# Two of eight exponent blocks of the initial state made on GpSimd, and its in-projections placed otherwise

## The chip, the cores and the metric

The kernel runs on the eight cores of one Trainium2 chip. Nothing passes between the cores. The metric is the device time of the slowest core in microseconds (us).

## What is computed

The input is [2, 4096, 512]. A Mamba layer with a residual and a layer norm is followed by a ternary feed-forward layer with residual and layer norm. Each core owns 1024 tokens of one batch row.

```python
xz = einsum('bld,ed->ble', hidden_states, in_proj_w); x, z = halves of xz      # 512 -> 2 x 1024
x = silu(causal conv of 4 taps over x + conv_b)
dt, Bm, Cm = split of einsum('bld,ed->ble', x, x_proj_w)                       # 64, 16, 16
dt = softplus(einsum('blr,dr->bld', dt, dt_proj_w) + dt_proj_b)
A = -exp(A_log)                                                                 # [1024, 16]
h_t = exp(dt_t * A) * h_(t-1) + dt_t * Bm_t * x_t;  y_t = sum_n h_t * Cm_t      # state [1024, 16]
y = (y + x * D) * silu(z);  out = einsum('ble,de->bld', y, out_proj_w)
x = layernorm(x + out);  x = layernorm(x + ffn(x))                              # W1, W2 quantised to -1, 0, 1
```

## The kernel before

A core needs the state h at the start of its own tokens. It computes that state from the up to 3072 tokens before them (masked where there are fewer), and all of the change lies in that part. The tokens before are taken backwards in time, so that the state is a weighted sum: the weight of token t is exp(A times the running sum r of dt between it and the core's first token), times dt*x and B. There are eight chunks (`PRE_CHUNKS`) of 384 tokens (`PRE_T`). A chunk has three blocks of 128 tokens, and a block has one group for each of the eight channel blocks i of 128 channels. So there are 192 groups g (`GROUPS`), 24 a chunk, and group g has i = g % 8.

For each group, with tokens on the partitions and 2048 columns (128 channels x 16 states):

- PE `make_arg` (L1949): four fp32 matmuls (eight records) multiply r of 32 channels with a diagonal matrix of A (`diag_a`, made once on GpSimd by `make_diag`, L851) into four PSUM banks `ARG`. The halves wait for the halves of the exponential of the group before.
- ACT `pre_exp` (L1181): two exponentials of 1024 columns from PSUM into `pre_p`, a ring of six slots (`P_RING`).
- DVE `pre_weigh` (L1540): pre_p times dt*x transposed, which PE `transpose_dtx` (L1936) makes for four groups at a time in PSUM.
- PE `sum_over_t` (L1963): every odd step, for two groups three steps back, 16 fp32 matmuls add the product with B (`pre_z`) into one PSUM bank.

Before that, each chunk m needs in turn: eight in-projections (`pre_in_proj`, L1881, "xz"), each read twice by ACT (`pre_take_xz`: L1110 into pre_x, L1116 into the ring pre_xz of three); three convolution taps for each block (`pre_conv`: even blocks on GpSimd, L865 and L868; odd ones on DVE, L1501); a silu on ACT with a table load before and behind (`pre_silu`, L1138, L995); the x projection (L1906), its transposes for B (L1916); eight dt projections (L1925), each read by ACT with Abs and Identity (L1162, L1163) and then Exp (L1165); the softplus out of rounding (DVE L1511), lift (DVE L1514, max(dt, 0) + e), logarithm (ACT L1173), excess (GpSimd L874) and sum (DVE L1521); dt*x (GpSimd L881); and the running sum r (`pre_scan`, DVE L1529). The ring pre_e has three slots (`E_RING`), so ACT takes dt of a block only when the sum three blocks earlier is done. In the main loop all gemms of these kinds go through one PSUM bank (`GEMM_BANK`), each waiting until ACT has read the one before.

The order is written out by hand. Every engine runs the same loop `for s in range(GROUPS)`, and dictionaries say what stands at step s besides the group itself. `when(m, ahead, u)` is step u of the chunk `ahead` chunks before m:

```python
XZ_STEP = steps(2, 2, 4)      # in-projection i of chunk m at u = 4 + 2i, two chunks ahead
DT_STEP = steps(1, 1, 5)      # dt projection i at u = 5 + 2i, one chunk ahead
ROUND_STEP, LN_STEP, EXCESS_STEP = steps(1, 1, 6), steps(1, 1, 8), steps(1, 1, 8)
SUM_STEP, DTX_STEP, SCAN_STEP = steps(1, 1, 10), steps(1, 1, 11), steps(1, 1, 13)
```

The silu of chunk m stands at u=21 two chunks ahead, after what else ACT does there. Chunks 0 and 1 are projected in a preamble ahead of the loop, with four banks. In the sixth loop chunk and the seventh the in-projections are the last of the tokens before and those of the core's own first 512 tokens (`own_in_proj`, L1895, "own x"); the eighth has none. After the 192 groups the state goes to `carry` and the core scans its own two chunks, which use `bb` (rows of B, loaded by SP at L618), and then runs the feed-forward part.

## Time and profile before

| | us |
|---|---|
| median of three runs | 1578.46 (1575.56 to 1589.7) |
| the profiled execution: time / span of the slowest core | 1578.51 / 1576.3 |
| spans of the eight cores | 1563.8 to 1576.3 |
| busy in the span: PE, DVE, ACT, POOL | 1363.5, 1234.3, 1036.7, 770.5 |
| initial state / the core's own scan / feed-forward | to about 936 / to about 1400 / to the end |

In the profile PE is TensorE, DVE VectorE, ACT ScalarE, POOL GpSimd and SP the engine that issues the DMAs. A row of a timeline gives the start and the duration in us, the engine, the line, the output and inputs, the number of instructions merged (x), and in brackets the idle time before and what ended it. A row of busy time by stage gives the window, its length, the busy us and instructions of PE, PE's weight loads, DVE, ACT and POOL, the granted clock of TensorE (1.00 is 2.4 GHz), the DMA share and GB/s.

### The profile page before, as it was taken

Reading aid. Unit: us, or ns where it says so; the run is one execution under the profiler, and the core shown is the slowest. Engines: PE = TensorE matmul, PEld = TensorE weight load, DVE = VectorE, ACT = ScalarE, POOL = GpSimd, SP = SyncE. Lnnn points to the kernel's source line nnn. Section 1 sums busy time; section 2 is a strip of 40 time slices with the busy share of each in tenths; the row PEclk is TensorE's granted clock in tenths of the full one; section 3 lists DMA queues with packets and bytes.
Section 4 is the critical chain, followed back from the end, with each engine's and each line's share of the span. In section 5 each row is a group of like instructions: output and inputs, shape, how many; then the busy total and the mean of one; then the engine's idle time right before and its main releaser. Section 6 shows DMA issues by size and latency. Waiting matters only on the chain.

```text
span 1576.3 us, 22905 instructions; the slowest of 8 cores (1563.8 to 1576.3 us)
## 1 busy us (share of the span) xinstructions
PE 1363.5 (86%) x8516; PEld 735.7 (47%) x8516; DVE 1234.3 (78%) x1166; ACT 1036.7 (66%) x1664; POOL 770.5 (49%) x676
## 2 busy tenths in 40 slices
PE   6839989899898998999989866799979778869997
PEld 3314434344343443433333324566556556555875
DVE  1277978979789698797996658999889999876554
ACT  2447777767677676776785547789887687851221
POOL 5983615527246254461120018987799788650000
PEclk9959999899899998998989878999989899989999
DMA  4200101100011010010000004333245353220101
GB/s 119 82 20 21 55 7 34 35 21 28 28 34 42 14 35 8 28 54 7 28 8 28 1 25 123 103 118 114 68 123 167 119 166 102 88 87 0 54 2 52
DMA packets 48124, 88.59 MB, mean 56 GB/s; under 512 B 6192, under 2 KB 10416, under 8 KB 47504
## 3 DMA queue, kind: packets, MB, share of 16 engines
q1 hardware_dynamic: 48016, 87.15, 18.3%
q8 instruction: 68, 1.11, 0.3%
q14 instruction: 40, 0.33, 0.1%
HBM read 82.87 MB, written 4.26 MB: 55 GB/s over the span
## 4 chain that ended last, share of the span: by engine, by line
PE 52%; DVE 16%; POOL 11%; ACT 11%; issue 9%; DMA 1%; SPq 0%; DVEq 0%; ACTq 0%; POOLq 0%
PE psum L1963 11%; PE psum L1949 11%; DVE h L1403 7%; PE psum L1881 7%; POOL dbu L958 6%; PE psum L2092 4%; PE psum L2105 4%; ACT pre_p L1181 3%; PE psum L1906 3%; PE psum L1925 2%; POOL pre_tmp L865 2%; PE psum L1758 2%; PE psum L1794 1%; ACT ch L1025 1%; PE psum L1895 1%
## 5 line engine op out<-in xcount | busy, mean ns | idle before, releaser
L1540 DVE TENSOR_TENSOR pre_p<-pre_p,psum 128x2048 f32<-128x2048 f32 x192 | 437.8, 2281 | 145.0 <-ACT pre_p L1181 144.2
L1181 ACT ACTIVATE pre_p<-psum 128x1024 f32<-128x1024 f32 x384 | 373.1, 1023 | 131.0 <-PE psum L1949 129.7
L1403 DVE TENSOR_TENSOR_SCAN h<-psum,carry,dbu 128x512 f32<-128x512 f32 x256 | 314.8, 1268 | 36.0 <-ACT psum L1012 17.5
L958 POOL TENSOR_TENSOR dbu<-dtx,bb 128x1024 f32<-128x1024 f32 x128 | 304.6, 2380 | 68.6 <-DVE dtx L1600 66.5
L1949 PE MATMUL psum<-diag_a,pre_r 32*128 32x512 f32 x1536 | 259.9, 681 | 48.3 <-ACT pre_p L1181 48.3
L1811 PE MATMUL psum<-ident,h 128*128 128x128 f32 x1024 | 165.6, 294 | 82.4 <-ACT ch L1025 56.4
L1012 ACT ACTIVATE psum<-dt,aneg 128x512 f32<-128x512 f32 x256 | 180.2, 706 | 68.3 <-DVE h L1403 61.7
L1963 PE MATMUL psum<-pre_p,pre_z 128*32 128x256 f32 x3072 | 216.5, 430 | 0.1
L1881 PE MATMUL psum<-pre_xt,win 128*128 128x387 f32 x512 | 185.3, 505 | 23.8 <-DMA wdt<-w_dt 13.7
L1025 ACT ACTIVATE ch<-psum,ct 128x256 f32<-128x256 f32 x416 | 176.1, 486 | 21.2 <-PE psum L1811 20.9
L1811 PEld LDWEIGHTS psum<-ident,h 128*128 128x128 f32 x1024 | 124.8, 150 | 139.8 <-DVE h L1403 48.4
L874 POOL TENSOR_TENSOR pre_e<-pre_e,pre_rounded 128x384 f32<-128x384 f32 x64 | 72.3, 1130 | 220.6 <-ACT pre_e L1173 220.6
L865 POOL TENSOR_SCALAR pre_tmp<-pre_xz,cw 128x384 f32<-128x384 f32 x96 | 127.5, 1328 | 102.8 <-ACT pre_x L1110 79.8
L1963 PEld LDWEIGHTS psum<-pre_p,pre_z 128*32 128x32 f32 x3072 | 98.3, 121 | 133.5 <-issue 75.6
L1881 PEld LDWEIGHTS psum<-pre_xt,win 128*128 128x128 f32 x512 | 93.3, 192 | 123.1 <-issue 37.1
L1949 PEld LDWEIGHTS psum<-diag_a,pre_r 32*128 32x128 f32 x1536 | 74.9, 193 | 157.5 <-issue 128.0
L881 POOL TENSOR_TENSOR pre_x<-pre_x,pre_r 128x384 f32<-128x384 f32 x64 | 63.8, 997 | 111.3 <-DVE pre_r L1521 111.3
L1817 PE MATMUL psum<-ident,ch 128*128 128x128 f32 x832 | 116.2, 286 | 1.5 <-DVE x L1430 1.5
L1817 PEld LDWEIGHTS psum<-ident,ch 128*128 128x128 f32 x832 | 103.0, 149 | 25.1 <-issue 22.1
L868 POOL TENSOR_TENSOR pre_x<-pre_x,pre_tmp 128x384 f32<-128x384 f32 x96 | 103.8, 1082 | 8.0
L1758 PE MATMUL psum<-xt,win 128*128 128x512 f32 x192 | 97.1, 613 | 3.1 <-ACT z L1081 3.0
L1321 ACT ACTIVATE hr<-psum,b1c 128x512 f32<-128x512 f32 x32 | 22.1, 689 | 112.1 <-PE psum L2092 112.1
(133 smaller groups left out, 1750.3 us busy)
## 6 DMA issues: line engine op xcount, KB each, us to landing
bb<-b_rows SPq DMA_DIRECT2D x128, 256.0 KB, 3.7
win<-w_in SPq DMA_DIRECT2D x96, 256.0 KB, 2.6
raw<-w SPq DMA_DIRECT2D x8, 1024.0 KB, 8.0
pre_xt<-x_pre SPq DMA_DIRECT2D x8, 774.0 KB, 6.3
wout<-w_out SPq DMA_DIRECT2D x8, 256.0 KB, 3.8
xres<-x_tm SPq DMA_DIRECT2D x2, 1024.0 KB, 7.5
x<-xres SPq DMA_DIRECT2D x2, 1024.0 KB, 6.1
xr<-x SPq DMA_DIRECT2D x2, 1024.0 KB, 5.3
```

Source lines behind the costliest of these rows:

```text
L865: nc.gpsimd.tensor_scalar(pre_tmp[:, :], pre_xz[b % XZ_RING][:, back:back + PRE_T], cw[:, i, KC - 1 - back:KC - back], None, ALU.mult).the ...
L958: nc.gpsimd.tensor_tensor(dbu[:, u % 2, :, :], dtx[:, pair(q), :], bb[:, u % BB_RING:u % BB_RING + 1, :].to_broadcast([P, 2, TC]), ALU.mul ...
L1012: nc.scalar.activation(DA[j][:, :], dt[:, c.par, i, :], ACT.Exp, scale=aneg[:, i, n:n + 1])\
L1025: ins = nc.scalar.activation(ch[:, b % 2, tb, :], HT[k][:, tb % 2, :], ACT.Copy, scale=ct[:, c.par, tb, n:n + 1])
L1181: nc.scalar.activation(to, ARG_HALF[half], ACT.Exp).then_inc(exp_done, 1)
L1403: nc.vector.tensor_tensor_scan(h[:, H_SLOT[u], j, :], DA[j][:, :], dbu[:, u % 2, j, :], carry[:, c.par, n, i:i + 1], ALU.mult, ALU.add).th ...
L1540: nc.vector.tensor_tensor(weights, weights, dtx_t.unsqueeze(2).broadcast_to([P, 4, NS, ROWS]), ALU.mult)\
L1811: ins = nc.tensor.transpose(HT[k][:, tb % 2, j * P:(j + 1) * P], h[:, H_SLOT[u], j, tb * P:(tb + 1) * P], ident[:, :])
L1817: return nc.tensor.matmul(Y[j][:, tb * P:(tb + 1) * P], src, ident[:, :], start=begins and tb == 0, stop=False, is_transpose=True, skip_gr ...
L1881: ins = nc.tensor.matmul(bank[:, 0:PRE_T + HALO], win[:, b % 2, k, :], pre_xt[m % 2][:, k, :], start=(k == 0), stop=(k == KM - 1))
L1949: ins = nc.tensor.matmul(ARG[part][:, :], pre_r[m % 2][rows, i, blk * P:(blk + 1) * P], diag_a[rows, i, :, :].rearrange("p n c -> p (n c)" ...
L1963: ins = nc.tensor.matmul(ACC[n % 4 * ROWS:(n % 4 + 1) * ROWS, 0:2 * P], pre_z[:, b % 2, n, column:column + ROWS], pre_p[:, slot:slot + 2, ...
```

## The change

- For i = 3 and 7 the exponent is no longer made by PE. PE transposes r of these two blocks once a chunk (`transpose_r`, three transposes each; at u=20 and u=22 of the chunk before), ACT copies it (`take_rt`), and GpSimd multiplies it with rows of exp(A_log) laid out over all partitions (`pool_arg`, one product of 2048 columns a group, issued three steps ahead, straight into pre_p). ACT takes the exponential in place with scale -1. The rows come by two broadcast DMAs of 1 MB and get their exp on ACT ahead of the first silu; one of them lies where bb is, so SP loads bb only after the last product.
- The dt chain runs in the order 0, 1, 2, 3, 7, 4, 5, 6.
- In-projections of a middle chunk stand at u = -3, -1, 6, 8, 10, 12, 16, 18 (so the first two are at u=21 and 23 of the loop chunk before) instead of 4, 6, ..., 18; those of chunk 2 and of the own x at -1, 6, 8, 10, 12, 14, 16, 18. The first one of chunk 2 is in the preamble. The convolution follows one step later.
- The two halves of the x projection stand at u = 2 and 3 (before 0 and 2), ACT's copies one step later.
- The convolutions of blocks 0, 2, 4 are GpSimd's, the other five DVE's (before four and four). The lift goes from DVE to GpSimd as a plain add, since ACT takes dt with Relu.

```diff
-XZ_STEP = steps(2, 2, 4)
-CONV_STEP = steps(2, 2, 5)
+BY_POOL_ARG = (3, 7)
+BY_PE_ARG = [i for i in range(NB) if i not in BY_POOL_ARG]
+DT_ORDER = [0, 1, 2, 3, 7, 4, 5, 6]
+DT_POS = {i: n for n, i in enumerate(DT_ORDER)}
+CONV_BY_POOL = (0, 2, 4)
+CONV_BY_DVE = tuple(i for i in range(NB) if i not in CONV_BY_POOL)
+POOL_AHEAD = 3
+def xz_slots(m):
+    first = (-3, -1, 6, 8, 10, 12, 16, 18) if 2 < m < OWN else (-1, 6, 8, 10, 12, 14, 16, 18)
+    return {when(m, 2, u): (m, i) for i, u in enumerate(first) if when(m, 2, u) >= 0}
+XZ_STEP = {s: step for m in range(2, OWN) for s, step in xz_slots(m).items()}
+OWN_X_STEP = {s: i for s, (_, i) in xz_slots(OWN).items()}
+CONV_STEP = {s + 1: step for s, step in XZ_STEP.items()}
...
-XD_STEP = {when(m, 1, u): (m, parts) for m in range(1, OWN + 1) for u, parts in ((0, range(4)), (2, range(4, NB)))}
-TAKE_XD_STEP = {when(m, 1, 2): m for m in range(1, OWN + 1)}
-BT_STEP = {when(m, 1, 3): m for m in range(1, OWN + 1)}
+XD_STEP = {when(m, 1, u): (m, parts) for m in range(1, OWN + 1) for u, parts in ((2, range(4)), (3, range(4, NB)))}
+TAKE_XD_STEP = {when(m, 1, 3): m for m in range(1, OWN + 1)}
+BT_STEP = {when(m, 1, 4): m for m in range(1, OWN + 1)}
+LIFT_STEP = steps(1, 1, 6)
+RT_STEP = {max(when(m, 0, u), n) if m else n: (m, i) for m in range(PRE_CHUNKS)
+           for n, (i, u) in enumerate(((3, -4), (7, -2))) if i in BY_POOL_ARG}
+POOL_ARG_STEP = {max(g - POOL_AHEAD, 0): g for g in range(GROUPS) if g % NB in BY_POOL_ARG}
-    return i % 2 == 0
+    return i in CONV_BY_POOL
...
-    before += [("dt", 0, i) for i in range(NB - 2, NB)]
+    before += [("dt", 0, DT_ORDER[NB - 2]), ("xz", 2, 0), ("dt", 0, DT_ORDER[NB - 1])]
...
+            for n, i in enumerate(BY_POOL_ARG):
+                sp.dma_start(a_rows[n].rearrange("p a n c -> p (a n c)"), a_mag[i:i + 1, :].to_broadcast([P, NS * P]))\
+                    .then_inc(a_rows_in, 16)
...
             sp.wait_ge(b_out, 16)
+            if BY_POOL_ARG:
+                sp.wait_ge(pool_arg_ready, pool_args(GROUPS))
...
+            def pre_lift(m, i):
+                b = m * NB + DT_POS[i]
+                pool.wait_ge(pre_e_ready, b + 1)
+                pool.wait_ge(pre_read["dt"], b + 1)
+                nc.gpsimd.tensor_tensor(pre_dt(m, i), pre_dt(m, i), pre_e[:, b % E_RING, :], ALU.add).then_inc(pre_lifted, 1)
+            def pool_arg(g):
+                b, i = divmod(g, NB)
+                m, blk = divmod(b, PRE_BLOCKS)
+                n = BY_POOL_ARG.index(i)
+                if g < NB:
+                    pool.wait_ge(a_rows_set, n + 1)
+                pool.wait_ge(pre_read["rt"], m * len(BY_POOL_ARG) + n + 1)
+                if g >= P_RING:
+                    pool.wait_ge(summed, (g - P_RING) // 2 + 1)
+                sums_of_dt = pre_rt[:, n, blk * P:(blk + 1) * P].rearrange("p (a c) -> p a c", c=ROWS)
+                nc.gpsimd.tensor_tensor(pre_p[:, g % P_RING, :, :, :], a_rows[n][:, :, :, :],
+                                        sums_of_dt.unsqueeze(2).broadcast_to([P, 4, NS, ROWS]), ALU.mult)\
+                    .then_inc(pool_arg_ready, 1)
...
-                nc.scalar.activation(pre_dt(m, i), bank, ACT.Identity, bias=bdt[:, i:i + 1]).then_inc(pre_read["dt"], 1)
+                nc.scalar.activation(pre_dt(m, i), bank, ACT.Relu, bias=bdt[:, i:i + 1]).then_inc(pre_read["dt"], 1)
...
+            def take_rt(m, i):
+                n = BY_POOL_ARG.index(i)
+                act.wait_ge(pre_full["rt"], m * len(BY_POOL_ARG) + n + 1)
+                if m:
+                    act.wait_ge(pool_arg_ready, pool_args((m * PRE_BLOCKS - 1) * NB + i + 1))
+                nc.scalar.activation(pre_rt[:, n, :], PG[PRE_BANK["rt", m, i]][:, 0:PRE_T], ACT.Copy).then_inc(pre_read["rt"], 1)
...
+            def exp_of_pool_arg(g):
+                act.wait_ge(pool_arg_ready, pool_args(g) + 1)
+                group = pre_p[:, g % P_RING, :, :, :].rearrange("p a n c -> p (a n c)")
+                nc.scalar.activation(group, group, ACT.Exp, scale=-1.0).then_inc(exp_done, 2)
...
-                dve.wait_ge(pre_read["dt"], b + 1)
-                nc.vector.scalar_tensor_tensor(pre_dt(m, i), pre_dt(m, i), 0.0, pre_e[:, b % E_RING, :], ALU.max, ALU.add)\
-                    .then_inc(pre_lifted, 1)
...
+            def transpose_r(m, i):
+                bank = pre_bank(("rt", m, i))
+                pe.wait_ge(pre_r_ready, m * NB + DT_POS[i] + 1)
+                for blk in range(PRE_BLOCKS):
+                    ins = nc.tensor.transpose(bank[:, blk * P:(blk + 1) * P], pre_r[m % 2][:, i, blk * P:(blk + 1) * P],
+                                              ident[:, :])
+                ins.then_inc(pre_full["rt"], 1)
...
                 for part in range(4):
                     if g and part % 2 == 0:
-                        pe.wait_ge(exp_done, 2 * (g - 1) + part // 2 + 1)
+                        pe.wait_ge(exp_done, 2 * arg_before(g) + part // 2 + 1)
...
-                make_arg(s)
+                if s % NB in BY_PE_ARG:
+                    make_arg(s)
+                if s in RT_STEP:
+                    transpose_r(*RT_STEP[s])
```

## Rows read from the trace of the kernel before

**Rows 1.** Busy time by stage: a steady chunk, the own-x chunk, the last chunk.
```profile
315.90:417.80 101.90, 95.14 (x704) 40.25 (x700) 86.37 (x70) 74.56 (x102) 46.16 (x44) 0.93 0.10 30
724.10:831.30 107.20, 101.83 (x704) 40.75 (x700) 91.34 (x91) 78.13 (x104) 18.64 (x26) 0.93 0.05 16
831.30:936.00 104.70, 91.75 (x672) 34.15 (x668) 62.12 (x34) 55.25 (x61) 1.45 (x3) 0.87 0.04 11
```

**Rows 2.** Timeline of PE, a pair of steps with in-projection and dt: start, us, what.
```profile
356.20 2.87 PE L1881 MATMUL psum<-pre_xt,win 128*128 128x387 f32 x8
359.00 1.14 PE L1949 MATMUL psum<-diag_a,pre_r 32*128 32x512 f32 x8
360.22 0.91 PE L1925 MATMUL psum<-pre_xd,wdt 64*128 64x384 f32 x2
361.06 1.93 PE L1963 MATMUL psum<-pre_p,pre_z 128*32 128x256 f32 x32
```

**Rows 3.** Timeline of ACT, the second copy out of that in-projection's bank.
```profile
359.68 0.48 ACT L1116 ACTIVATE pre_xz<-psum 128x387 f32<-128x387 f32 x1
```

**Rows 4.** Timeline of PE at a chunk's end (u=20, 21, 21, next u=0).
```profile
397.46 1.14 PE L1949 MATMUL psum<-diag_a,pre_r 32*128 32x512 f32 x8
400.67 2.90 PE L1949 MATMUL psum<-diag_a,pre_r 32*128 32x512 f32 x8 [2.07 <-ACT pre_p L1181]
403.50 3.64 PE L1963 MATMUL psum<-pre_p,pre_z 128*32 128x256 f32 x32
...
418.49 1.14 PE L1949 MATMUL psum<-diag_a,pre_r 32*128 32x512 f32 x8
```

**Rows 5.** Timeline of ACT at that end: the load ahead of silu, the exponentials behind.
```profile
404.72 1.28 ACT L1138 ACT_TABLE_LOAD   x1
...
410.19 1.94 ACT L1181 ACTIVATE pre_p<-psum 128x1024 f32<-128x1024 f32 x2
```

**Rows 6.** Busy time and granted clock, one microsecond of that end; columns as rows 1.
```profile
401.00:402.00 1.00, 1.00 (x6) 0.50 (x4) 0.96 (x2) 0.86 (x2) 0.07 (x1) 0.52 0.00 0
```

**Rows 7.** Timeline of PE in the last chunk: one pair and the next thing.
```profile
855.62 1.14 PE L1949 MATMUL psum<-diag_a,pre_r 32*128 32x512 f32 x8
858.02 1.95 PE L1949 MATMUL psum<-diag_a,pre_r 32*128 32x512 f32 x8 [1.26 <-ACT pre_p L1181]
...
862.82 0.66 PE L1936 MATMUL psum<-ident,pre_x 128*128 128x128 f32 x4
```

**Rows 8.** Timeline of ACT in the preamble: a late copy, and the first exponentials.
```profile
95.47 0.49 ACT L1116 ACTIVATE pre_xz<-psum 128x387 f32<-128x387 f32 x1 [10.31 <-POOL pre_x L868]
...
115.45 1.94 ACT L1181 ACTIVATE pre_p<-psum 128x1024 f32<-128x1024 f32 x2
```

**Rows 9.** The page's costliest groups: GpSimd's convolution (busy, mean ns).
```profile
L865 POOL TENSOR_SCALAR pre_tmp<-pre_xz,cw 128x384 f32<-128x384 f32 x96 | 127.5, 1328 | 102.8 <-ACT pre_x L1110 79.8
...
L868 POOL TENSOR_TENSOR pre_x<-pre_x,pre_tmp 128x384 f32<-128x384 f32 x96 | 103.8, 1082 | 8.0
```

**Rows 10.** By tile and by line: GpSimd's diagonals and dbu, ns min/median/max.
```profile
L851 POOL TENSOR_TENSOR diag_a<-diag_row,aneg x8: 1045/1046/1362, 51.5 to 73.7; 128x512 f32<-128x512 f32 x8
...
L958 POOL TENSOR_TENSOR dbu<-dtx,bb x128: 2333/2362/3387, 939.2 to 1395.3; 128x1024 f32<-128x1024 f32 x128
```

**Rows 11.** Timeline of DVE at the chunk's end: convolution and scan of u=19.
```profile
400.18 1.92 DVE L1501 SCALAR_TENSOR_TENSOR pre_x<-pre_xz,cw,pre_x 128x384 f32<-128x384 f32 x3
402.01 1.75 DVE L1529 TENSOR_TENSOR_SCAN pre_r<-ones_pair,pre_r 128x384 f32<-128x384 f32 x1
```

**Rows 12.** By line: the lift on DVE, ns min/median/max.
```profile
L1514 DVE SCALAR_TENSOR_TENSOR pre_r<-pre_r,pre_e x64: 544/554/1368, 60.1 to 819.0; 128x384 f32<-128x384 f32 x64
```

**Rows 13.** Timeline: a rounding on DVE alone, then one beside a GpSimd product.
```profile
885.50 0.69 DVE L1376 TENSOR_SCALAR rounded<-soft 128x1024 f32<-128x1024 f32 x1
...
944.40 2.35 POOL L958 TENSOR_TENSOR dbu<-dtx,bb 128x1024 f32<-128x1024 f32 x1
...
945.27 2.04 DVE L1376 TENSOR_SCALAR rounded<-soft 128x1024 f32<-128x1024 f32 x1
```

More of the change, by code:

```diff
@@ L249, with pe_args, pool_args, arg_before @@
 Z_STEP = {b * NB - 1: b for b in range(2, GROUPS // NB)}
-CORR_STEP = when(OWN, 2, 2)
+CORR_STEP = when(OWN, 2, -2)
 OWN_EXP_STEP, OWN_ROUND_STEP, OWN_LN_STEP, OWN_EXCESS_STEP, OWN_SUM_STEP = (when(OWN, 1, u) for u in (11, 12, 13, 15, 16))
+RT_STEP = {max(when(m, 0, u), n) if m else n: (m, i) for m in range(PRE_CHUNKS)
+           for n, (i, u) in enumerate(((3, -4), (7, -2))) if i in BY_POOL_ARG}
+POOL_ARG_STEP = {max(g - POOL_AHEAD, 0): g for g in range(GROUPS) if g % NB in BY_POOL_ARG}
 def by_pool(i):
-    return i % 2 == 0
+    return i in CONV_BY_POOL
+def pe_args(g):
+    return sum(n % NB in BY_PE_ARG for n in range(g))
+def pool_args(g):
+    return sum(n % NB in BY_POOL_ARG for n in range(g))
+def arg_before(g):
+    before = [n for n in range(g) if n % NB in BY_PE_ARG]
+    return before[-1] if before else None
 def pre_gemms():
@@ L372, in layer @@
         rstd2 = over("rstd2", [P, TB], "wdt", 4 * DM + 128)
+        a_rows_1 = sb("a_rows_1", [P, 4, NS, ROWS])
+        a_rows = [over("a_rows_0", [P, 4, NS, ROWS], "bb", 0), a_rows_1]
+        pre_rt = sb("pre_rt", [P, 2, PRE_T])
         def pair(q):
@@ L915, in _ @@
                 place_b(b)
[L916 to L921 removed]
+            pre_lift(0, DT_ORDER[0])
+            for n in range(NB + 1):
+                if n + 1 < NB:
+                    pre_lift(0, DT_ORDER[n + 1])
+                if n < NB:
+                    pre_excess(0, DT_ORDER[n])
+                if n:
+                    pre_make_dtx(0, DT_ORDER[n - 1])
+                if n == 2:
                     pre_conv(1, 4)
[L923 to L924 removed]
+                if n == NB - 1:
+                    pre_conv(2, 0)
             first = Chunk(0)
@@ L1188, in _ @@
             pre_take_xz(1, 0)
+            for n in range(len(BY_POOL_ARG)):
+                act.wait_ge(a_rows_in, 16 * len(BY_POOL_ARG))
+                nc.scalar.activation(a_rows[n][:, :, :, :], a_rows[n][:, :, :, :], ACT.Exp).then_inc(a_rows_set, 1)
             pre_silu(0)
@@ L1205, in _ @@
             for s in range(GROUPS):
-                for half in range(2):
-                    pre_exp(s, half)
+                if s % NB in BY_POOL_ARG:
+                    exp_of_pool_arg(s)
+                else:
+                    for half in range(2):
+                        pre_exp(s, half)
+                if s in RT_STEP:
+                    take_rt(*RT_STEP[s])
                 if s in XZ_STEP:
```

143 lines of the change are left out of this document (75 added, 68 removed).

## The prediction

> **What bounds the kernel now.** I read the spans of the cores first (they agree within 1%), then the busy time by stage, then the lines of the middle, the timelines of PE, ACT, DVE and POOL, and last the waits. The change touches the initial state only, which runs from the start to about 936 us of 1576: a preamble, then 192 groups in eight chunks of 24. I call the groups steps, and a chunk's steps u=0 to 23. A steady chunk lasts 101.9 us, the own-x chunk 107.2, the last 104.7; PE is busy 90% or more of the first two, DVE 85%, POOL under half, and in the last chunk POOL has nearly nothing [rows 1]. So PE looks like the bound and GpSimd like free room. The timeline qualifies that. In the steps that carry an in-projection (even) and a dt projection (odd), all small gemms share one bank. The in-projection ends at 359.08, ACT copies it out until 360.16, and the dt projection starts at 360.22, 1.14 us later; the exponent matmuls of the odd step take 1.14 us and stand exactly in that gap [rows 2, 3]. At the chunk's end (u=20 to 23) PE is not the bound: it takes 21.0 us from the exponents of u=20 (397.46) to those of the next u=0 (418.49), with an idle stretch of 2.07 us, and sums of 3.64 us against 1.93 [rows 2, 4]. ACT holds that stretch: the table loads and the silu keep it from 404.72 to 410.19 [rows 5]. After the idle stretch the granted clock is 0.52 in the window 401 to 402, the lower level of 1.2 GHz, and the long sum is that level's [rows 4, 6]. In the last chunk, which has no in-projections, PE waits 1.26 us in each pair for ACT's exponential before it may make the odd step's exponents; such a pair takes 7.2 us, and 0.6 more where dtx is transposed [rows 7].
>
> **The change, part by part.** Blocks 3 and 7 lose their exponent matmuls; both are odd steps (u = 3, 7, 11, 15, 19, 23). 48 of 192 groups, six a chunk.
>
> *Preamble.* Before, ACT waits 10.31 us for a GpSimd convolution at 95.47, and the first exponential starts at 115.45 [rows 8]: the GpSimd queue sets this part. It holds eight convolutions, each three times (1.33 + 1.08) = 7.2 us [rows 9]. Now two of those are gone from ahead of the last logarithm (block 6 of both chunks goes to DVE; that of chunk 2 comes after it): -14.5. Two fewer diagonals of 1.05 us: -2.1 [rows 10]. Eight lifts come over from DVE at about the 1.08 us of such an add: +8.5 [rows 9]. That is -8; the shorter dt chain on DVE gives some more. The two exponentials of a_rows (twice the 1.94 us of a group [rows 5]) take the place of a wait for the convolution of block 6, so they cost nothing; the 2 MB that SP loads for them lie ahead of the third weight load and could cost up to 3. Between -3 and -14, taken -10.
>
> *Steps with an in-projection and a GpSimd odd step* (7, 11, 19 in a steady chunk): the dt projection waits for ACT's copy anyway, so the 1.14 us are removed from a gap and nothing is saved [rows 2, 3]. A pair was 2.80 + 1.22 + 0.84 from start to start, 1.87 for the sum and 1.07 for the even step's exponents, 7.8 us, and stays that.
>
> *Steps that lose the in-projection* (4 and 14): pair 4/5 now has the small transposes of B in the bank, whose copy follows both exponentials of step 4. PE: 0.6 + 1.1 + 0.4 + 0.8 wait + 1.1 + 0.8 + 1.9 = 6.6 against 8.4: -1.8. Pair 14/15 falls to what DVE needs (two weightings of 2.2 us, a rounding, a sum and a scan, 6.3 to 7) against some 8.4: -1.7. The x projections, now both after u=2, no longer hide a wait of one exponential; with the exponents of u=3 gone that is -0.5. Together -4 a chunk.
>
> *The end of the chunk.* Here three things are added. The transposes of the sums of dt for block 3 stand at u=20 behind PE's exponents, and need the scan that DVE does at u=19. That scan ends at 403.76, 6.3 us after the exponents of u=20 start [rows 4, 11]. Without the lifts (0.55 us each, 1.37 at worst [rows 12]) I take 5.0. PE, in order, has behind it the exponents of u=21, which started 3.2 us after those of u=20, and ACT behind them its exponential. Then the in-projection at u=21 stands ahead of the silu on ACT, which must copy it out first; and the one at u=23 waits for the bank, which ACT frees only after the silu, an exponential and a copy. Counted from the exponents of u=20: transposes done 5.5, exponents of u=21 done 7.3, in-projection done 12.0, copied 13.2, silu done 18.7, exponential 20.6, copy 21.1, in-projection 26, sum 28.7, transposes and then u=0 at 29.5. Before it was 21.0: +8.5. Bounds: with all of PE at the full clock (in-projection 2.9, sum 1.9) it is 23.8, +2.8; all at the lower one (5.7, 3.6) 32.2, +11.2. PE stands idle for 4 us and again for 5 in this stretch where 2.07 was followed by the lower level [rows 4, 6], so I lie near the upper end.
>
> A steady chunk is thus +8.5 - 4 = +4.5 (from -1.2 to +7.7); there are five with both in-projections: +22 (-6 to +38). The sixth has only the one at u=23, of the own x: +1.
>
> *Own-x chunk* [rows 1]: no in-projection at its end; the exponents of u=23, which PE made after the silu, are gone, and those of the next u=0 can start right after one half exponential: exponential of u=21 done at 8.8, silu 5.5 and about 1 for its wider tiles, 1.1, so 16.4 instead of 21: -4.6. The in-projection of u=4 is gone: -2.4. Taken -7 (-4 to -9).
>
> *Last chunk:* where the odd step is GpSimd's, PE has 1.1 + 1.1 + 1.9 and waits for nothing; ACT needs two groups of 1.94 and a copy, DVE two of 2.2, so a pair takes 4.5 instead of 7.2 [rows 7]. That is -2.7, six times: -16 (-11 to -19).
>
> *GpSimd's own load.* A product of 2048 is not in the trace. Below: four times the diagonal's 1.046 us for 512, also a product of broadcasts, 4.1; above: twice the 2.36 us of dbu, 4.7 [rows 10]. I take 4.4, between the two. A chunk on POOL: 6 x 4.4 + 8 lifts + 8 excesses + 8 dtx + 3 x 7.2 = 73 us against 46 [rows 1, 9]. It fits 102, but from u=6 to 12 it is 31 us in some 29. I count nothing for it: each product is issued three steps ahead, and the silu stretch covers that of u=23.
>
> *DVE:* one more convolution (1.92 us [rows 11]), eight lifts fewer (0.55 to 1.37 each): about -4 a chunk, counted in the 5.0 above and otherwise given to the next paragraph.
>
> *The port.* DVE's rounding of 128x1024 takes 0.69 us alone and 2.04 when it starts under a GpSimd product that runs to 946.75; it then ends 0.56 later [rows 13]. DVE's operations with all inputs in SBUF (convolution, rounding, sum, scan) thus wait for the whole of a GpSimd product; the scan shows it with 1.75 [rows 11]. The weighting, with an input in PSUM, does not. New: 48 products of 4.4 us. Nothing (they fall into weightings) to a half product each, 2.2 x 48 = 106 us of DVE time, of which DVE's free 15% takes much. Taken 0, since the lifts that left DVE were the ones hit most; the upper end is a rival. The Trainium skill ("SBUF — State Buffer", section "SBUF: two separate sides") calls this an exclusive lock held for the whole instruction, for a DVE operation with two SBUF inputs against a GpSimd one that reads SBUF; by that rule the rival is real, and the trace agrees in the rows just named.
>
> **Sum:** -10 + 22 + 1 - 7 - 16 = -10. The profiled execution took 1578.5 us (span 1576.3, 2.2 around it), the median of the runs is 1578.46, so they are one: 1578.5 - 10 = 1568.5. A measurement here can tell about 1% (16 us) from no change.
>
> **Rivals.** *A, the end of the chunk is cheap.* The scan is early, PE stays at 2.4 GHz, the chunk end costs 3: -14 (preamble) - 6 (five chunks) - 2 - 9 - 18 = -49, 1529. For it: DVE loses its lifts. Against: idle stretches there already lead to the lower clock.
> *B, the port (slower).* The products at u=8, 12 and 16 start right after an excess, about when DVE reaches its convolutions at u=9, 13 and 17. PE's bank waits for ACT, ACT's dt copy for DVE's sum of three blocks earlier, so DVE may lag by under a step (4 us). If a product stands in the way by 2.2 us and its half reaches the path in 42 of them, +45: 1613. It decides once DVE is busy over 95% of a steady chunk. Against: DVE has 15 us free a chunk, but less in u=12 to 19.
> *C, GpSimd's queue is late.* The product for u=15 stands behind a convolution, a lift and an excess; if two products a chunk come 2.5 us late in six chunks, +30: 1598.
> *D, the matmuls that go were in a gap everywhere,* the last chunk too: +8 to +16 net with the chunk ends, 1590. Against: the 1.26 us wait of rows 7 is directly removed.
>
> **Chances.** Forecast 0.45 (its own range 1552 to 1585), A 0.27, B 0.15, C 0.08, D 0.05. Faster by over 1% (under 1562.7): A and a quarter of the forecast, 0.38. Slower by over 1% (above 1594.3): B, C and a little of the rest, 0.25. Within 1%: 0.37. The range 1530 to 1604 leaves out most of B and the far end of A.
>
> **What would show it.** First exponential near 105 us instead of 115.45; steady chunks 104 to 109 us, own-x about 100, last about 89; PE's transposes at u=20 waiting 3 to 5 us for the scan; granted clock in steady chunks under 0.93; POOL 73 us a chunk; products of 4.1 to 4.7 us. I am wrong if steady chunks come under 101 us (then A), or if DVE's small operations grow by over 10 us a chunk (B), or exponentials wait for the products (C).

## The result and the profile after: 5.9% slower

The changed kernel takes 1675.57 us (median of 4 runs, 1674.08 to 1769.96), the kernel before beside it 1584.08 (1575.56 to 1697.61): the ratio is 1.0593, 95% interval 1.0513 to 1.0674. The forecast was 1568.5, the range up to 1604. Single executions in which one die shows a lower clock are some per cent longer for every kernel here, which is why some medians below lie far above the lowest time; chunks and cores are read where the clock shows nothing of that.

Where the time went, from the first transposes of dtx in each chunk (PE's timeline), the slowest core of each kernel:

| stretch | before, us | after, us | difference | forecast |
|---|---|---|---|---|
| to the first transposes | 101.91 | 100.22 | -1.7 | -10 |
| first chunk | 112.1 | 130.0 | +17.9 | +4.5 |
| chunks two to five | 4 x 102.0 | 4 x 119.5 | +70.2 | +18 |
| sixth chunk | 102.1 | 117.6 | +15.4 | +1 |
| own-x chunk | 107.2 | 116.4 | +9.2 | -7 |
| last chunk | 105.0 | 90.8 | -14.2 | -16 |
| the rest, to the end | 640.0 | 641.0 | +1.0 | 0 |

The last chunk gained what was forecast; all chunks before it lost. The same stages as [rows 1], by busy time (columns: us, busy PE, PEld, DVE, ACT, POOL with counts, PE clock, DMA share, GB/s), of the kernel after:

```profile
469.45:588.92 119.47, 93.29 (x661) 40.81 (x657) 93.87 (x63) 74.95 (x98) 75.17 (x52) 0.89 0.08 25
825.98:942.41 116.43, 94.81 (x653) 38.59 (x649) 97.81 (x77) 75.37 (x98) 50.39 (x32) 0.91 0.04 13
942.41:1033.20 90.79, 76.78 (x624) 29.54 (x620) 72.58 (x36) 56.04 (x57) 31.26 (x12) 0.89 0.04 13
```

PE has no more to do than before (93.3 us against 95.1) and is now idle for 26 us of a steady chunk. POOL's 75 us are the 73 forecast. DVE has eight lifts less (7.5 us in a chunk before) and one convolution more (1.9), which should be some 5 us less, and is busy for 7.5 us more. By line, DVE of the same steady chunk (busy us, mean ns):

```profile
L1643 DVE TENSOR_TENSOR pre_p<-pre_p,psum 128x2048 f32<-128x2048 f32 x24 | 54.6, 2280 | 25.3 <-ACT pre_p L1271 24.3 <-ACT pre_p L1277 0.9
L1607 DVE SCALAR_TENSOR_TENSOR pre_x<-pre_xz,cw,pre_x 128x384 f32<-128x384 f32 x15 | 17.0, 1136 | 0.4
L1624 DVE SCALAR_TENSOR_TENSOR pre_r<-pre_e,pre_r 128x384 f32<-128x384 f32 x8 | 11.1, 1390 | 0.0
```

In a chunk of the kernel before, the convolution's instruction has a mean of 615 ns and the sum's 788. The weighting, which has one input in PSUM, is untouched. How that reaches PE is seen at the middle of a chunk. Timeline of the kernel after (start us, us), first POOL, then DVE:

```profile
408.77 4.87 POOL L941 TENSOR_TENSOR pre_p<-a_rows,pre_rt 128x2048 f32<-128x2048 f32 x1
...
416.01 1.31 POOL L949 TENSOR_TENSOR pre_e<-pre_e,pre_rounded 128x384 f32<-128x384 f32 x1
...
449.99 4.66 POOL L941 TENSOR_TENSOR pre_p<-a_rows,pre_rt 128x2048 f32<-128x2048 f32 x1
```
```profile
411.35 5.12 DVE L1607 SCALAR_TENSOR_TENSOR pre_x<-pre_xz,cw,pre_x 128x384 f32<-128x384 f32 x3
...
420.51 0.55 DVE L1624 SCALAR_TENSOR_TENSOR pre_r<-pre_e,pre_r 128x384 f32<-128x384 f32 x1
...
450.17 4.89 DVE L1624 SCALAR_TENSOR_TENSOR pre_r<-pre_e,pre_r 128x384 f32<-128x384 f32 x1
```

The product runs until 413.64; the convolution that started in it takes 5.12 in place of 1.92 [rows 11], and the sum is late. Of the 3.2 us more, 2.1 lie in the first tap, which ends at 414.06; the other two run beside GpSimd's dt*x and lift. At 449.99 a product and a sum start almost together, and the sum of 0.55 us takes 4.89. Behind the first place, on ACT and PE:

```profile
421.15 0.58 ACT L1244 ACTIVATE pre_e<-psum,bdt 128x384 f32<-128x384 f32 x1 [5.50 <-DVE pre_r L1624]
```
```profile
422.25 5.07 PE L1982 MATMUL psum<-pre_xt,win 128*128 128x387 f32 x8 [7.18 <-ACT pre_r L1245]
...
447.14 0.88 PE L2046 MATMUL psum<-ident,pre_r 128*128 128x128 f32 x3 [6.45 <-DVE pre_r L1632]
449.97 3.18 PE L1982 MATMUL psum<-pre_xt,win 128*128 128x387 f32 x8
458.33 0.52 PE L2046 MATMUL psum<-ident,pre_r 128*128 128x128 f32 x3 [2.25 <-DVE pre_r L1632]
462.10 5.53 PE L1982 MATMUL psum<-pre_xt,win 128*128 128x387 f32 x8 [3.25 <-ACT pre_rt L1256]
```

ACT may not take dt out of the bank before DVE's sum of three blocks earlier, PE's in-projection waits 7.18 us for the bank, and then needs 5.07 us where it needed 2.87 [rows 2]: PE had stood idle, and the granted clock of 422 to 428 us is 0.61, most of it at the lower level of 1.2 GHz. The last four rows are the chunk's end, with both transposes waiting for the scan and the second in-projection for the bank.

### The profile page after: what moved, and what is told of

Its sections match the earlier page's. It is cut to its first block, busy times and chain, and to the rows that moved or that the text cites. A ratio compares the mean times of both kernels' runs of the same rounds, so it can differ in the third digit from the quotient of the medians.

```text
span 1674.2 us, 22276 instructions; the slowest of 8 cores (1653.5 to 1674.2 us)
## 1 busy us (share of the span) xinstructions
PE 1340.1 (80%) x8180; PEld 738.7 (44%) x8180; DVE 1302.1 (78%) x1126; ACT 1042.3 (62%) x1634; POOL 999.2 (60%) x738
## 4 chain that ended last, share of the span: by engine, by line
PE 39%; DVE 24%; issue 12%; POOL 12%; ACT 11%; DMA 1%; SPq 0%; DVEq 0%; ACTq 0%; POOLq 0%
PE psum L2073 7%; PE psum L2059 7%; PE psum L1982 7%; DVE h L1509 6%; POOL dbu L1040 5%; DVE pre_p L1643 5%; DVE pre_x L1607 4%; ACT pre_p L1271 3%; PE psum L2205 3%; PE psum L2218 3%; PE psum L2007 2%; POOL pre_tmp L918 2%; DVE pre_r L1624 2%; ACT ch L1107 2%; PE psum L1859 2%
## 5 line engine op out<-in xcount | busy, mean ns | idle before, releaser
L1271 ACT ACTIVATE pre_p<-psum 128x1024 f32<-128x1024 f32 x288 | 279.3, 1024 | 131.8 <-PE psum L2059 131.6
L941 POOL TENSOR_TENSOR pre_p<-a_rows,pre_rt 128x2048 f32<-128x2048 f32 x48 | 220.8, 4600 | 115.7 <-PE psum L2073 115.7
L1982 PE MATMUL psum<-pre_xt,win 128*128 128x387 f32 x512 | 216.4, 573 | 80.1 <-ACT pre_r L1245 44.4
L2059 PE MATMUL psum<-diag_a,pre_r 32*128 32x512 f32 x1152 | 191.9, 674 | 31.3 <-ACT pre_p L1271 31.3
L1982 PEld LDWEIGHTS psum<-pre_xt,win 128*128 128x128 f32 x512 | 107.7, 221 | 192.5 <-issue 64.2
L1107 ACT ACTIVATE ch<-psum,ct 128x256 f32<-128x256 f32 x416 | 177.8, 494 | 21.2 <-PE psum L1912 21.0
L1607 DVE SCALAR_TENSOR_TENSOR pre_x<-pre_xz,cw,pre_x 128x384 f32<-128x384 f32 x120 | 127.0, 1059 | 36.6 <-ACT pre_xz L1198 33.8
L918 POOL TENSOR_SCALAR pre_tmp<-pre_xz,cw 128x384 f32<-128x384 f32 x72 | 94.2, 1309 | 53.8 <-ACT pre_x L1192 29.2
L1192 ACT ACTIVATE pre_x<-psum,cb,cw 128x384 f32<-128x384 f32 x64 | 43.0, 672 | 93.5 <-PE psum L1982 93.4
L1859 PE MATMUL psum<-xt,win 128*128 128x512 f32 x192 | 96.9, 612 | 3.1 <-ACT z L1163 3.0
```

Source lines behind the costliest of these rows:

```text
L941: nc.gpsimd.tensor_tensor(pre_p[:, g % P_RING, :, :, :], a_rows[n][:, :, :, :], sums_of_dt.unsqueeze(2).broadcast_to([P, 4, NS, ROWS]), AL ...
L1107: ins = nc.scalar.activation(ch[:, b % 2, tb, :], HT[k][:, tb % 2, :], ACT.Copy, scale=ct[:, c.par, tb, n:n + 1])
L1271: nc.scalar.activation(to, ARG_HALF[half], ACT.Exp).then_inc(exp_done, 1)
L1607: nc.vector.scalar_tensor_tensor(x_out, pre_xz[b % XZ_RING][:, back:back + PRE_T], cw[:, i, KC - 1 - back:KC - back], x_out, ALU.mult, ALU ...
L1982: ins = nc.tensor.matmul(bank[:, 0:PRE_T + HALO], win[:, b % 2, k, :], pre_xt[m % 2][:, k, :], start=(k == 0), stop=(k == KM - 1))
L2059: ins = nc.tensor.matmul(ARG[part][:, :], pre_r[m % 2][rows, i, blk * P:(blk + 1) * P], diag_a[rows, BY_PE_ARG.index(i), :, :].rearrange(" ...
```

## The experiments

Two suspects: **the products** beside DVE (rival B) and **the chunk's end** with its two in-projections. The table has one steady chunk of each kernel with two parts of it (PE's timeline, cut at the transposes of dtx every four steps), and beside it the shortest and the longest of the steady chunks on all cores, which in some kernels differ by more than the effects:

| kernel | steady chunk | all steady chunks (mean) | u=12 to 19 | u=20 to 23 | own-x | last |
|---|---|---|---|---|---|---|
| before | 102.0 | 101.0 to 102.2 (101.8) | 34.0 | 20.9 | 107.2 | 96.9 to 105.0 |
| after | 119.5 | 115.9 to 119.7 (118.9) | 39.2 | 30.5 | 116.4 | 90.8 |
| products in four parts | 116.1 | 114.7 to 118.2 (116.4) | 38.4 | 29.4 | 115.8 | 94.1 to 95.4 |
| no products | 105.3 | 105.3 to 106.4 (105.8) | 33.2 | 25 | 105.3 | 99.9 to 106.4 |
| old in-projection steps | 109.1 | 108.9 to 111.4 (109.4) | 39.6 | 20.5 | 119.5 | 90.8 |
| fills for products | 109.3 | 109.3 to 113.8 (111.0) | 34.8 | 28.0 | 108.5 | 94.4 |
| fills, old steps | 105.9 | 101.8 to 106.8 (105.6) | 37.7 | 15.2 | 112.7 | 93.2 |
| no products, old steps | 102.4 | 102.0 to 103.3 (102.4) | 33.0 | 19.2 | 106.9 | 101.5 |
| one block of two, old steps | 109.2 | 105.8 to 109.5 (107.6) | 38.5 | 18.2 | 111.7 to 115.0 | 96.9 to 100.0 |
| before + products | 111.9 | 111.7 to 113.6 (112.5) | 45.7 | 19.2 | 117.8 | 101.8 |
| before + fills | 102.4 | 102.2 to 104.2 (102.8) | 36.2 | 19.1 | 110.3 | 98.7 |

**1. The products cut in four** (four of 512 columns in place of one of 2048).

```diff
-nc.gpsimd.tensor_tensor(pre_p[:, g % P_RING, :, :, :], a_rows[n][:, :, :, :], ...)
+for a in range(4):
+    nc.gpsimd.tensor_tensor(pre_p[:, g % P_RING, a, :, :], a_rows[n][:, a, :, :], ...)
```


> The changed kernel with each GpSimd product of 2048 columns issued as four of 512; nothing else. The port theory (DVE's operations with all inputs in SBUF wait for the whole of a running GpSimd product, 4.6 us): the longest hold falls to about 1.2 us, steps u=16 to 19 of a steady chunk fall from 25.6 to about 18 us and the kernel from 1676 to 1610 to 1640. The rival (the placement at the chunk's end and the order of the queues costs the time): GpSimd does the same work in the same order, so 1665 to 1685.


The profiled execution took 1662.62 us against 1675.94 of the changed kernel, a gain of 0.8% (runs 1662.62 to 1734.63): far from the port theory's 1610 to 1640, just under the rival's range. The own-x chunk's u=12 to 19 fell from 47.2 to 40.4 us, but the chunk by 0.6 alone, and the last chunk grew; u=12 to 19 of a steady chunk fell by 0.8. In the steady chunks DVE's longest small operation fell from 4.90 to 1.91 us, near what the theory said, but its busy time in a steady chunk from 93.9 to 89.2 us alone, where it is 80.7 without products (2). Shorter instructions without gaps between them leave some two thirds of the hold.

**2. No products:** `BY_POOL_ARG = (3, 7)` becomes `()`.


> The changed kernel with all eight exponent blocks on PE again; the new places of the in-projections, the order of dt, the convolutions 3 to 5 and the lifts on GpSimd stay. The port theory: most of the loss goes, 1575 to 1600. The rival (placement): the two in-projections at the chunk's end still cost some 8 us a chunk, without the gain of the last chunk, so 1620 to 1650.


Runs of 1617.42 and 1718.52 us; cores 2 to 5 of the profiled one end at 1585 to 1593. A steady chunk takes 105.3 us: 14 of the 17.5 us lost are gone. Busy time of it:

```profile
320.78:426.08 105.30, 95.37 (x704) 40.77 (x700) 80.67 (x63) 74.94 (x102) 46.20 (x46) 0.95 0.10 29
```

DVE is busy for 13.2 us less than with products, with the same 63 groups. This kernel also lacks the transposes of the sums, ACT's copies of them and its waits for the products, so the 14 us are not the port's alone.

**3. The in-projections at their old steps** (u=4, 6, ... 18), with the products.


> The changed kernel with the in-projections and their convolutions back at u=4, 6, ..., 18 (none at the chunk's end, none of chunk 2 in the preamble); products stay on GpSimd. The port theory: little is won, 1640 to 1675, since every middle step now has a convolution for the products to hit. The rival (placement): the +9.6 us of a chunk's end goes, 1610 to 1630.


1637.3 us, 1.0292 (1.0254 to 1.0331) of before: between the two ranges, so each theory has part of the loss. The end falls from 30.5 to 20.5 us, though both transposes of the sums are still there at u=20 and 22. So the in-projections at u=21 and 23 cost the 10 us there, not the transposes.

**4. Fills for products:** three memsets of 2048, 2048 and 1024 columns, 4.6 us in all; the exponents of blocks 3 and 7 are left out.


> The changed kernel with each product replaced by GpSimd fills of the same slot (three in a chain, about 4.5 us together), which read nothing; the exponents of blocks 3 and 7 are left out so. If the port is held through the reading side only: as e1 or lower, 1590 to 1630. If any GpSimd instruction holds DVE off, or if it is GpSimd's lateness: 1660 to 1680.


1667.21 us (1643.52 to 1755.17); cores 2 to 7 of the profiled one end at 1611 to 1624. The steady chunks take 111.0 in the mean: with GpSimd busy for as long, and reading nothing, some 8 us come back.

**5. Both:** fills and the old steps.


> The changed kernel with both suspects taken out at once: the products are fills that read nothing (they leave out the exponents of blocks 3 and 7), and the in-projections stand at the even steps from u=4 as before. Theory (two causes, the products' reads beside VectorE and the crowded end of a chunk): steps u=12 to 19 take 34 to 36 us (fills alone 34.8, changed kernel 39.2), u=20 to 23 take 20 to 22 (old slots alone 20.5, fills alone 28.0), a steady chunk 102 to 105 us, and the kernel ends within 20 us of the one before, rather below it for the last chunk. Rival (one cause, which either edit alone half removes, or that the longer POOL time itself is the loss whatever it reads): a steady chunk stays at 107 us or more and the kernel 2% or more above the one before.


1595.23 us, 1.0114 (1.0098 to 1.013) of before; 105.9 us a chunk, just outside what the theory of two causes expected, and under the rival's 107. The u=12 to 19 take 37.7, above the theory's 36. About 4 us a chunk were thus of neither kind (see 11).

**6. The transposes of the sums one step later** (u=21 and 23).


> The changed kernel, with the transposes of the sums of dt one step later (u=21 and 23 in place of 20 and 22). Theory (TensorE stands at the end of a chunk because these transposes wait for VectorE's scan of the block, 6.45 us at u=20): the wait shrinks to under 3 us, u=20 to 23 go from 30.5 to 26 to 28 us, a steady chunk to 115.5 to 117.5, and the kernel falls by 1 to 1.5%. Rival (the two in-projections and the silu pass between them hold the bank, and the scan's wait lies beside that): u=20 to 23 stay within 1 us of 30.5, the wait only moves to the in-projection at u=22, and the kernel stays within 0.5% of the changed one.


1696.46 us, 1.077 (1.0736 to 1.0804) of before, worse than the change. Neither theory: the end grew from 30.5 to 34.0. PE's timeline of this kernel:

```profile
455.86 0.87 PE L2046 MATMUL psum<-ident,pre_r 128*128 128x128 f32 x3 [0.52 <-DVE pre_r L1632]
457.31 5.14 PE L1982 MATMUL psum<-pre_xt,win 128*128 128x387 f32 x8 [0.58 <-ACT pre_rt L1256]
465.32 0.55 PE L2046 MATMUL psum<-ident,pre_r 128*128 128x128 f32 x3
473.60 5.53 PE L1982 MATMUL psum<-pre_xt,win 128*128 128x387 f32 x8 [7.74 <-ACT pre_rt L1256]
```

The wait for the scan is gone (0.52), as the theory said, but the two users of the one bank now follow each other in the same step, on either side of the silu: the second in-projection waits 7.74 us for ACT's copy. The wait for the scan had lain under that.

**7. The kernel before with products in the last chunk alone**, for blocks 1 and 3.

```diff
+def in_pool(g):
+    return g >= FROM and g % NB in BY_POOL_ARG and g != FROM + 5   # FROM: first step of the last chunk
...
-make_arg(s)
+if not in_pool(s):
+    make_arg(s)
```


> The kernel before, with GpSimd's products only in the last chunk of the initial state, where no in-projection and few convolutions stand, for blocks 1 and 3 (six of its 24 steps); the in-projections stay at the even steps. Theory (the step without TensorE's two products is what the change gains, 13.9 us in the last chunk of the changed kernel, and port and chunk end are what it loses): the last chunk falls from 104.7 to 89 to 93 us, the seven before stay within 1 us of the kernel before each, and the kernel is 8 to 14 us (0.5 to 0.9%) faster than before. Rival (the gain of the last chunk came with the losses of the chunks before, by work done ahead): the last chunk stays at 98 us or more and the kernel within 0.3%.


**1568.53 us, 0.9933 (0.992 to 0.9947) of before:** 0.7% faster, and faster than both kernels, as the theory said. The last chunk takes 89.0 to 91.4 us on seven cores and 94.7 on the eighth (before: 97 to 105 over its cores); the seven chunks before it are unchanged.

**8. Block 5 as well,** from the second of its three time blocks.


> As the one with blocks 1 and 3, and block 5 from the second of the last chunk's three time blocks on (eight of 24 steps). Theory: a step more given over saves 2.0 to 2.5 us each, so the last chunk falls by another 3 to 5 us to 85 to 90 us and the kernel is 11 to 19 us faster than before. Rival (VectorE or GpSimd bounds the last chunk by then): no more than 1 us beyond the one with two blocks.


1573.43 us, 0.9968 (0.9958 to 0.9979): worse than with two. The theory missed; the rival had the time, as nothing is gained, but not the reason. Busy time of the last chunk with two and with three blocks, and DVE's and PE's timelines with three:

```profile
829.97:919.00 89.03, 73.91 (x624) 29.52 (x620) 68.19 (x35) 53.95 (x55) 26.25 (x11) 0.94 0.04 13
```
```profile
830.26:927.80 97.54, 77.30 (x611) 30.81 (x607) 74.24 (x35) 53.95 (x54) 35.78 (x13) 0.84 0.04 12
```
```profile
878.50 3.77 DVE L1454 TENSOR_SCALAR rounded<-soft 128x1024 f32<-128x1024 f32 x1
...
900.72 4.39 DVE L1466 SCALAR_TENSOR_TENSOR dt<-soft,dt 128x1024 f32<-128x1024 f32 x1
```
```profile
885.62 2.90 PE L2036 MATMUL psum<-diag_a,pre_r 32*128 32x512 f32 x8 [7.56 <-ACT pre_p L1241]
```

No engine is the bound. PE has 13 instructions less and is busy for longer: its clock is 0.84 in place of 0.94. DVE has the same 35 groups and 6 us more of them; a product from 877.19 to 881.71 held the rounding, one from 899.49 to 904.02 the sum, and PE stood idle for 7.56 us behind the first.

**9 and 10. The kernel before with extra work on GpSimd** at the steps of the change's products, whose result nobody reads: a product of 128x2048 of two constant tables, or three fills.

```diff
+if s % 4 == 0:
+    nc.gpsimd.tensor_tensor(spare, diag_a[:, 0:4, ...], diag_a[:, 4:8, ...], ALU.mult)   # 9
+    # 10: memset(spare) of 2048, 2048 and 1024 columns
```


> The kernel before, and nothing of the change but six extra GpSimd products of 128x2048 a chunk, issued at the same steps (u=0, 4, ... 20); they read two constant tables in SBUF and write a spare tile that nobody reads, so the computation is the same. Theory (the port and GpSimd's own queue cost more than half of the loss): a steady chunk goes from 102 to 105 to 109 us, most of it in u=12 to 19 (34.0 before, 36 to 40 here), and the seven full chunks add 20 to 50 us. Rival (the products as such cost nothing, and the loss is in the exponents' new way over transposes, copies and waits): a steady chunk stays within 1 us of 102.

> As the one with extra products, with three fills (2048, 2048 and 1024 columns, 4.6 us in all) in place of each product: they hold GpSimd as long and read nothing. Theory (reads share VectorE's port, fills do not): u=12 to 19 are shorter than with products by 2 us or more; what is left above 34.0 is GpSimd's queue, 0 to 4 us a chunk. Rival (only GpSimd's time counts): within 1 us of the kernel with extra products in every quarter.


With products 1670.49 us (1669.65 to 1676.48); cores 2 to 7 of the profiled one end at 1648 to 1653, those of the kernel before at 1564 to 1576, some 5% earlier. The steady chunks take 112.5 in the mean, above the 109 of the theory. With fills 1650.59 (1595.7 to 1741.42), 1.0147 (1.0115 to 1.0179) of before; a steady chunk takes 102.4 on core 0, which ends at 1574.0, and 102.8 in the mean. This settles it: nothing of the change is in the kernel, and products alone cost 10.7 us a chunk, fills for the same time 1.0. Busy time of a steady chunk, with products and then with fills:

```profile
453.28:565.13 111.85, 96.05 (x703) 41.16 (x699) 101.09 (x70) 74.67 (x102) 74.64 (x51) 0.93 0.09 27
```
```profile
419.31:521.75 102.44, 93.53 (x704) 40.00 (x700) 89.11 (x69) 74.79 (x102) 73.56 (x63) 0.95 0.10 29
```

DVE is busy for 12 us more beside products than beside fills. The timelines of one place, with products and then with fills:

```profile
507.43 4.51 POOL L876 TENSOR_TENSOR spare<-diag_a 128x2048 f32<-128x2048 f32 x1
...
507.60 4.56 DVE L1524 TENSOR_SCALAR pre_rounded<-pre_e 128x384 f32<-128x384 f32 x1
...
513.50 0.58 ACT L1175 ACTIVATE pre_e<-psum,bdt 128x384 f32<-128x384 f32 x1 [5.29 <-DVE pre_r L1534]
...
514.61 4.48 PE L1894 MATMUL psum<-pre_xt,win 128*128 128x387 f32 x8 [4.74 <-ACT pre_r L1176]
```
```profile
473.44 4.78 POOL L877 MEMSET spare<- 128x2048 f32 x3
...
473.45 2.01 DVE L1523 TENSOR_SCALAR pre_rounded<-pre_e 128x384 f32<-128x384 f32 x1
475.38 0.54 DVE L1526 SCALAR_TENSOR_TENSOR pre_r<-pre_r,pre_e 128x384 f32<-128x384 f32 x1
```

A product and a rounding begin 0.17 us apart; the rounding of 0.35 us takes 4.56, and ACT and PE wait for what stands behind it. A chunk meets this twice, at u=12 and 16, and u=12 to 19 grow by 12 us. The other four products hold DVE's scan and rounding too (3.96 us for a scan at u=20 to 23), and those steps take no longer than before. The fills hold a rounding too, but only to the end of the first (1.8 us), and not the lift at 475.38, though the fills run on to 478.22.

**11. No products, in-projections at the old steps;** the lifts on GpSimd, the block order and the five convolutions on DVE stay.


> The changed kernel with no block by GpSimd and the in-projections at the old even steps; lifts on GpSimd, block order and the spread of the convolutions (five on VectorE) stay. Theory (one block and two blocks both take 109.1 us because three convolutions in a row on VectorE, at u=15, 17 and 19, set u=16 to 19 whatever the products do): a steady chunk takes 105 to 107 us, u=16 to 19 20 us or more. Rival (one product at u=12 is enough for the whole loss): 102 to 103 us a chunk, u=16 to 19 17 to 18.


1593.98 us, 1.0003 (0.994 to 1.0067); a steady chunk 102.4, u=16 to 19 16.8. The theory fell: without products, five convolutions on DVE cost nothing.

**12. One block of two** (`BY_POOL_ARG = (7,)`), old steps.


> The changed kernel with the in-projections at the old even steps and one block of eight (block 7) by GpSimd in place of two: three products a chunk. Theory (each product costs a steady chunk about the same): the 7 us that a steady chunk has above the one before halve, 105 to 106.5 us, and the kernel is within 1% of the one before. Rival (a threshold, GpSimd late only when two products fall among three convolutions): a steady chunk within 1 us of 102 and the kernel faster by 0.3 to 0.8%, as the last chunk still gains.


1630.05 us, 1.0312 (1.0202 to 1.0422). The steady chunks take 105.8 to 109.5 us, by core and chunk: the shortest are the theory's, the longest as long as with two blocks, and the rival's 102 is nowhere. Three products thus cost 3 to 7 us a chunk where six cost 7. In u=16 to 19 they cost nearly as much as six (21.2 to 22.3 us; 22.8 with two blocks, 16.8 with none), though one product alone falls in u=12 to 19, that at u=12; the others of block 7 are at u=4 and 20.

**13. The lifts back on DVE,** old steps.

```diff
+nc.vector.scalar_tensor_tensor(pre_dt(m, i), pre_dt(m, i), 0.0, pre_e[...], ALU.max, ALU.add)   # behind the rounding
...
-if s in LIFT_STEP:
-    pre_lift(*LIFT_STEP[s])
```


> The changed kernel with the in-projections at the old even steps (109 us a steady chunk, 22.8 us in u=16 to 19), and the lifts back on VectorE, as one instruction after each rounding. Theory (GpSimd's queue is late in u=12 to 19, so that the lift, and the logarithm, excess and sum behind it, are late): GpSimd loses 8 us a chunk, u=16 to 19 fall to 18 to 20 and a steady chunk to 105 to 107 us, though eight more instructions of VectorE lie open to the products. Rival (the port alone): u=16 to 19 grow, and a chunk takes 110 us or more.


1675.21 us, 1.0609 (1.0514 to 1.0704); a steady chunk 115.9 against 109.1, u=12 to 19 46.7 against 39.6. The rival was right: beside the products, the lifts cost 7 us a chunk more on DVE than on GpSimd.

**14. The extra products of 9 in halves,** held until a weighting of DVE begins.

```diff
+if s % 2 == 0:
+    pool.wait_ge(exp_done, 2 * (s + 1) + 2)
+    nc.gpsimd.tensor_tensor(half of spare, ...)
```


> The kernel before with the same extra products a chunk as g1_before_products, cut in two halves of 1024 columns, twelve a chunk, each held until ACT has finished the exponentials of the next odd step, which is when VectorE starts a weighting of 2.3 us. Theory (a product costs what it takes from a VectorE operation without PSUM that starts beside it; a half of 2.3 us fits under a weighting): a steady chunk takes 102 to 105 us in place of 111.9. Rival (any product costs wherever it is, or the gate makes GpSimd's queue late): 109 us or more.


1635.37 us, 1.0291 (1.0208 to 1.0374); the steady chunks 106.3 to 109.3 (mean 108.2, in place of 112.5), mostly between the two. Two fifths of the loss are gone. POOL and DVE, where a half falls right and where not:

```profile
505.12 2.38 POOL L877 TENSOR_TENSOR spare<-diag_a 128x1024 f32<-128x1024 f32 x1 [0.33 <-ACT pre_p L1197]
...
513.58 2.51 POOL L877 TENSOR_TENSOR spare<-diag_a 128x1024 f32<-128x1024 f32 x1 [0.82 <-ACT pre_p L1197]
```
```profile
505.13 2.27 DVE L1556 TENSOR_TENSOR pre_p<-pre_p,psum 128x2048 f32<-128x2048 f32 x1
...
513.80 2.70 DVE L1537 SCALAR_TENSOR_TENSOR pre_r<-pre_e,pre_r 128x384 f32<-128x384 f32 x1
```

The first lies under its weighting and costs nothing. At 513.58 ACT had finished the exponentials before DVE came to the weighting, and the sum pays 2.70 us in place of 0.55. The gate says that DVE may start, not that it does.

**15. One input:** a tensor_scalar of 128x2048 for the product of 9.


> As g1_before_products, but the extra instruction is a tensor_scalar with one input in SBUF, 128x2048, in place of a product of two. Theory (any GpSimd instruction that reads SBUF in this way holds VectorE off): VectorE's rounding or lift that starts under it grows by what is left of it, and a steady chunk takes 106 us or more (111.9 with the product; the instruction may be shorter). Rival (two inputs are needed): 102 to 103.5 us, as with fills.


1603.0 us, 1.0083 (1.0054 to 1.0112); the steady chunks 103.3 in the mean, the rival's range. The instruction takes 1.9 us, less than half of a product, so the time decides nothing. The rows do: beside one from 475.93 to 477.93 a lift, which has two inputs in SBUF, and beside one at 493.83 for 1.89 us a rounding:

```profile
476.10 2.24 DVE L1526 SCALAR_TENSOR_TENSOR pre_r<-pre_r,pre_e 128x384 f32<-128x384 f32 x1
...
494.07 1.86 DVE L1523 TENSOR_SCALAR pre_rounded<-pre_e 128x384 f32<-128x384 f32 x1
```

Both are held until some 0.2 to 0.4 us behind it. A fill of the same length held the rounding but not the lift (10), so it is the lift that shows it: one input on GpSimd's side is enough.

**16. The change with old steps and gated halves.**

```diff
+pool.wait_ge(exp_done, 2 * (g - 3 + half) + 2)
+nc.gpsimd.tensor_tensor(pre_p[:, slot, 2 * half:2 * half + 2, :, :], ...)
```


> The changed kernel with the in-projections at the old even steps, and each product cut in two halves, held until ACT has finished the exponentials of the third and of the second step ahead of their group, so that they run under VectorE's weightings. Theory (placement is what the products cost): a steady chunk takes 105 to 107 us (what the kernel without products takes), the last chunk 90 to 93, and the kernel is within 1% of the one before. Rival (the gates bring late exponentials, or the port costs anyway): 109 us or more a chunk, 2.5% or more slower.


1638.26 us, 1.0296 (1.0182 to 1.041), a steady chunk 109.2 (105.9 to 111.5), as without gates (1637.3). The rival's time. Some halves miss as in 14: on core 0 one starts at 512.24, and a rounding 0.18 us behind it takes 2.37. How much of the loss is theirs is not shown.

## Why the prediction was wrong, by its steps

**The port was taken at 0: this step failed.** Added alone, the products cost 10.7 us a steady chunk (9); with only the reads taken out of the change some 8 come back (4), and 14.2 with GpSimd's time, the transposes and the copies as well (2). The first seven chunks lost 113 us together; without products they take 93 us less (749 for 842), and products alone add 76 to the kernel before (805 for 729).

The prediction had the mechanism (rival B, at 0.15), its place (convolutions at u=13 and 17, the sum, ACT's dt copy, the bank), and also the price on DVE: 2.2 us a product, and DVE is busy for 13.2 us more with the six products of a chunk than without, 2.2 for each. What failed is what it let this time cost: nothing in the sum, because DVE had 15% free and lifts left it, and half in rival B, with DVE busy over 95% of a chunk as the condition. All of it came back in the chunk's time, 14.2 us, with DVE busy for 79% of a chunk. A free share of a chunk says little, as it is an average. In u=12 to 19 of the kernel before DVE is nearly full, 33.23 of 33.96 us:

```profile
362.92:396.88 33.96, 32.35 (x245) 14.02 (x241) 33.23 (x31) 26.35 (x40) 23.14 (x21) 1.00 0.16 48
```

There, in 9, two products cost 12 us, and the four elsewhere nothing. In the changed kernel a second thing shows: GpSimd issues its product right behind the excess for which DVE's sum waits, so the two start 0.18 us apart (449.99 and 450.17), and the sum pays the whole instruction. Of the six products of such a chunk this one holds a whole operation, three hold the start of a convolution for 1.3 to 2.1 us, two hold nothing. PE's lower clock after the idle time comes on top (0.89 in a steady chunk, 0.95 without products). The Trainium skill ("SBUF — State Buffer", section "SBUF: two separate sides") has the pair locked for the whole instruction; 4.56 us for a rounding beside a product of 4.51 agrees.

**The chunk's end: size right in sum, cause wrong.** Forecast 29.5 us, measured 30.5; the transposes waited until 7.6 us after the exponents of u=20, for a scan that was taken to be done at 5.0. But with the in-projections at the old steps the transposes cost nothing (3): it is the in-projections on either side of the silu that do. With the new steps and no products the end takes 25 us, +4, nearer to rival A, and with fills 28.0; as 2 takes out the transposes too, their part in these 3 us stays open. The upper bound of a steady chunk is also mis-added, 11.2 - 4 is 7.2 and not 7.7, which changes nothing. Together the two causes take 7 us more than apart: 102.4 without either, 105.3 with the new steps, 109.1 with the products, 119.5 with both.

**The middle of a chunk, -4:** pair 14/15 gained (u=12 to 15 fell from 16.6 to 13.6 us), pair 4/5 did not (16.2 to 17.0), and without products u=0 to 19 take what they did before. This step missed by 4.

**The preamble, -10:** the first exponential came at 111.14 in place of 115.45 [rows 8], 4.3 earlier, and the first transposes 1.7. ACT's copy behind the convolution of block 4 was earlier by 7 us (88.63 for 95.47), as summed, but ACT then waits 4.01 and 2.46 us for roundings of DVE: the sum by GpSimd's queue left out that DVE becomes the next bound.

**Own-x chunk, -7:** +9.2. Without products it takes 105.3, that is -2; its end gained 1.8 of the 4.6 forecast, u=4 to 7 nothing of the 2.4. The products add 11.

**Last chunk, -16:** -14.2 on the slowest cores, but only -8 against the median core of the kernel before (98.7; 96.9 to 105.0 over its cores), so that the agreement is in part luck: the rows of the prediction are of the one core that took longest. Pairs of 4.1 us exist where 4.5 was forecast (966.91 to 971.00 in the kernel after).

**POOL's load** came out (73 us forecast, 75 measured, products of 4.55 us at the median for 4.4). Rival C, its queue, is real in part: with fills and old steps a chunk takes 3.5 us more than without (5 and 11). It is not told apart from the hold of fills on roundings that 10 shows, nor from the transposes and copies.
